# Moving the experts' row sums, a power and a refill between the engines of an attention stage

### What is the reference?

```python
# x: [8, 512, 128]
x = x + attn_a(layernorm(x))
x = x + ffn(layernorm(x))
x = x + attn_b(layernorm(x))
x = x + ffn(layernorm(x))

def attn_b(x):     # attention across the 16 heads of one token
    q = rope(x @ Wq + bq); k, v = split((x @ Wdown + bdown) @ Wup + bup); k = rope(k)
    att = softmax(einsum('bthd,btgd->bthg', q, k) / sqrt(8))
    return einsum('bthg,btgd->bthd', att, v) @ Wout + bout

def ffn(x):        # two best of 24 experts for each token, weighted by a softmax
    return sum(gate[e] * (gelu(x @ w1[e] + b1[e]) @ w2[e] + b2[e]) for e in top2(x)) + x
```

### What was edited?

Five things change in attention b. Groups 2 to 7 of the experts' results are added by TensorE (three products with the identity into a bank) and copied to X by ScalarE, where GpSimd did two additions. Of the two layernorms' deviations GpSimd keeps the power and one product; VectorE adds the epsilon and turns the sign, and forms `RSG1`. GpSimd sends a group's eight rows as four and four in two slots, before as three, three and two in three. The empty rows are issued by ScalarE at the ends of slots 0, 6, 12 and 18; before, SyncE issued them between the fetches. On VectorE the choice of the two best experts starts at the end of its slot, and part of the statistics runs one slot earlier.

```diff
 STEP_FIRST = 4
+EMPTY_AT = (0, 6, 12, 18)
...
+        psY2 = psS[1][:, :].rearrange("p (t d) -> p t d", t=GT)
...
-        def empty_rows(sp, ph, c):
+        def empty_rows(eng, ph, c):
...
-                sp.dma_start(places[e:e + 6, c * chunk:(c + 1) * chunk, :].rearrange("e (p a) w -> p e (a w)", p=P),
+                eng.dma_start(places[e:e + 6, c * chunk:(c + 1) * chunk, :].rearrange("e (p a) w -> p e (a w)", p=P),
                              XI[:, :, :].rearrange("p a w -> p (a w)").unsqueeze(1).broadcast_to([P, 6, STEP * ROW_W])
                              ).then_inc(f_empty[c], 16)
...
+
+        def add_eps(dve, n, stats, var_done, done):
+
+            dve.wait_ge(var_done, n + 1)
+            dve.tensor_scalar(stats[:, :, 0], stats[:, :, 0], -1.0, None, ALU.mult)
+            dve.tensor_scalar(stats[:, :, 1], stats[:, :, 1], EPS, None, ALU.add).then_inc(done, 1)
+
+        def power(pool, n, stats, rsd, shift, eps_done, power_done, done):
+
+            pool.wait_ge(eps_done, n - GROUPS + 1)
+            pool.tensor_tensor(rsd, stats[:, :, 1], NHALF[:, :], ALU.pow).then_inc(power_done, 1)
+            pool.wait_ge(power_done, n - GROUPS + 1)
+            pool.tensor_tensor(shift, stats[:, :, 0], rsd, ALU.mult).then_inc(done, 1)
+
+        def group_power(pool, n, par):
+
+            group = slice(par * GT, (par + 1) * GT)
+            power(pool, n, MEAN[:, group, :], RSD[:, group], SHIFT[:, group], f_eps, bf_pow, f_rstd)
+
+        def route_power(pool, n):
+            wait(pool, r_xg, n)
+            wait(pool, r_xadd, n)
+            power(pool, n, MEG, RSG[:, :], SHG[:, :], r_eps, br_pow, r_rstd)
 
...
-        def keep_more(pool, n):
-
-            wait(pool, r_xadd, n)
-            pool.wait_ge(r_rstd, n + 1)
-            pool.tensor_scalar(RSG1[:, :], RSG[:, :], 1.0, None, ALU.add).then_inc(r_more, 1)
+        def keep_more(dve, n):
+
+            wait(dve, r_xadd, n)
+            dve.wait_ge(r_rstd, n + 1)
...
                 if ph == 0:
                     fetch(sp, ph, g, 1)
-                    if 1 <= g <= GROUPS // 2:
-                        sp.wait_ge(f_refill, 2)
-                        empty_rows(sp, 1, g - 1)
                 if ph == 1 and g >= SEND_LAG:
                     send_group(g - SEND_LAG)
...
             def slot(T, s, g):
                 if exists(T + 1):
                     products(T + 1, (s + 1) % RING)
-                if s % GT == 0:
-                    if 1 <= g + 1 < GROUPS:
-                        group_deviation(pool, GROUPS + g + 1, (g + 1) % 2)
-                    if routed(g - 2):
-                        route_numbers(pool, GROUPS + g - 2, g % 2, GT * (g - 2))
-                    if 2 <= g + 2 < GROUPS:
-                        combine(pool, 0, g + 2, g % 2)
+                if s % GT == 0 and 1 <= g + 1 < GROUPS:
+                    group_power(pool, GROUPS + g + 1, (g + 1) % 2)
+                if s % GT == 3 and routed(g - 1):
+                    route_power(pool, GROUPS + g - 1)
+                if s % GT == 0 and routed(g - 2):
+                    route_numbers(pool, GROUPS + g - 2, g % 2, GT * (g - 2))
                 if s % GT == 1 and routed(g - 3):
                     route_settle(pool, GROUPS + g - 3)
-                if s % GT == 3 and routed(g - 1):
-                    wait(pool, r_xadd, GROUPS + g - 1)
-                    route_deviation(pool, GROUPS + g - 1)
-                    keep_more(pool, GROUPS + g - 1)
-                if s % GT > 0 and routed(g - 3):
-                    rows = (((0, 0), (0, 1), (1, 0)), ((1, 1), (2, 0), (2, 1)), ((3, 0), (3, 1)))[s % GT - 1]
+                if s % GT in (1, 2) and routed(g - 3):
+                    rows = [(t, k) for t in range(2 * (s % GT) - 2, 2 * (s % GT)) for k in range(2)]
                     route_send(pool, GROUPS + g - 3, (g - 3) % 2, rows)
 
-            group_deviation(pool, GROUPS, 0)
+            group_power(pool, GROUPS, 0)
             over_eights(slot)
...
                 if half == 0:
                     pe.wait_ge(b_p2, T + 1)
                     wait(pe, b_wv, T - 1)
+                    if s % GT == 3 and T // GT + 3 < GROUPS:
+                        pe.wait_ge(f_done, T // GT + 4)
                 for v in range(half * H // 2, (half + 1) * H // 2):
                     mm = pe.matmul(psS[s % 2][:, 0:D], IDF[:, :], PROD2[s % 2][:, v, :, :], start=(v == 0), stop=(v == H - 1))
                 if half == 1:
                     mm.then_inc(b_sum, 1)
+
+            def gather(m, T):
+
+                y = YC[:, 2 + m % 2]
+                pe.wait_ge(f_yc[0][m % 2], (m - m % 2) * 16 + 32)
+                wait(pe, b_wv, T - 1)
+                for i, rows in enumerate((y[:, 0], y[:, 1], tiles_at(X, GT * m, GT))):
+                    mm = pe.matmul(psY2, IDF[:, :], rows, start=(i == 0), stop=(i == 2))
+                mm.then_inc(f_gather, 1)
 
             def slot(T, s, g):
...
+                if s % GT == 3 and 2 <= g + 3 < GROUPS:
+                    gather(g + 3, T)
...
+            def gathered(m):
+
+                act.wait_ge(f_gather, m - 1)
+                act.wait_ge(f_done, m)
+                act.activation(tiles_at(X, GT * m, GT), psY2, ACT.Copy).then_inc(f_done, 1)
...
+                if s % GT == 3 and 2 <= g + 3 < GROUPS:
+                    gathered(g + 3)
+
+            def slot_end(T, s, g):
+                slot(T, s, g)
+                if T in EMPTY_AT:
+                    act.wait_ge(f_refill, 2)
+                    empty_rows(act, 1, EMPTY_AT.index(T))
 
             normalize(0, 0, 0)
-            over_eights(slot)
+            over_eights(slot_end)
 
...
                     dve.tensor_reduce(ATT[:, s % 2], PROD[:, s % 2], AX.X, ALU.add).then_inc(b_att, 1)
-                if s % GT == 2 and routed(g - 2):
-                    route_top(dve, GROUPS + g - 2, 0)
...
                     dve.reciprocal(ARS[:, V % 2, :], ASUM[:, :]).then_inc(b_rs, 1)
-                if s % GT == 2 and routed(g - 2):
-                    route_top(dve, GROUPS + g - 2, 1)
...
                     dve.wait_ge(f_done, g + 3)
+                    dve.wait_ge(b_xs, max(GT * (g + 1), 0))
                     for i in range(6):
                         group_stats(dve, GROUPS + g + 2, GT * (g + 2), g % 2, i)
+                    add_eps(dve, GROUPS + g + 2, MEAN[:, g % 2 * GT:g % 2 * GT + GT, :], f_var, f_eps)
+                if s % GT == 1 and routed(g - 1):
+                    dve.wait_ge(b_x, GT * (g - 1) + 2)
+                    route_stats(dve, GROUPS + g - 1, GT * (g - 1), 0)
                 if s % GT == 2 and routed(g - 2):
-                    for i in range(2, 6):
+                    for i in range(6):
                         route_top(dve, GROUPS + g - 2, i)
                 if s % GT == 2 and routed(g - 1):
                     dve.wait_ge(b_x, GT * g)
-                    for i in range(6):
+                    for i in range(1, 6):
                         route_stats(dve, GROUPS + g - 1, GT * (g - 1), i)
+                    add_eps(dve, GROUPS + g - 1, MEG, r_var, r_eps)
+                if s % GT == 0 and routed(g - 2):
+                    keep_more(dve, GROUPS + g - 2)
```

More of the change, by code:

```diff
@@ L188, in hybrid_layer @@
         r_more = sem("r_more")
+        f_gather = sem("f_gather")
+        f_eps = sem("f_eps")
+        r_eps = sem("r_eps")
+        bf_pow = sem("bf_pow")
+        br_pow = sem("br_pow")
         r_xg = sem("r_xg")
@@ L411, in empty_rows @@
             if c == GROUPS // 2 - 1:
-                sp.dma_start(places[:, TOKENS:REGION, :].rearrange("e p w -> p e w")[:, 0:NE],
+                eng.dma_start(places[:, TOKENS:REGION, :].rearrange("e p w -> p e w")[:, 0:NE],
                              XI[:, 0:1, :].broadcast_to([P, NE, ROW_W])).then_inc(f_empty[c], 16)
                 if ph == 0:
-                    sp.dma_start(rows_in[DUMMY:DUMMY + P, :], XI[:, 0, :]).then_inc(f_empty[c], 16)
+                    eng.dma_start(rows_in[DUMMY:DUMMY + P, :], XI[:, 0, :]).then_inc(f_empty[c], 16)
         def emptied(eng, ph, c):
@@ L606, in route_rows @@
                 dve.tensor_copy(POS[:, par, :, :], POSF[:, :, :]).then_inc(r_pos, 1)
-        def keep_more(pool, n):
-            wait(pool, r_xadd, n)
-            pool.wait_ge(r_rstd, n + 1)
-            pool.tensor_scalar(RSG1[:, :], RSG[:, :], 1.0, None, ALU.add).then_inc(r_more, 1)
+        def keep_more(dve, n):
+            wait(dve, r_xadd, n)
+            dve.wait_ge(r_rstd, n + 1)
+            dve.tensor_scalar(RSG1[:, :], RSG[:, :], 1.0, None, ALU.add).then_inc(r_more, 1)
         def keep_scaled(act, n, T0):
@@ L872, in combine @@
             eng.tensor_tensor(y[:, 0], y[:, 0], y[:, 1], ALU.add).then_inc(f_ysum, 1)
-            eng.wait_ge(f_ysum, n + 1)
+            eng.wait_ge(f_ysum, 2 * ph + g + 1)
             eng.tensor_tensor(x, x, y[:, 0], ALU.add).then_inc(f_done, 1)
@@ L1135, in attb_dve @@
                 group_stats(dve, GROUPS, 0, 0, i)
```

(1 more changed line is left out.)

### What does the profiler show before the change?

One profiled execution on the slowest core, in us unless ns is written; L12 is line 12 of the kernel. 1 busy time (PEld: TensorE's weight loads), 2 busy tenths in 40 slices (PEclk: granted clock), 3 DMA queues, 4 the chain that ended last, 5 costly groups with the idle time before them and its releaser, 6 DMA issues.

```text
span 1273.6 us, 28863 instructions
## 1 busy us (share of the span) xinstructions
PE 1009.2 (79%) x9560; PEld 788.0 (62%) x9560; DVE 745.8 (59%) x2060; ACT 701.0 (55%) x2110; POOL 757.3 (59%) x1122
## 2 busy tenths in 40 slices
PE   2798988888889863999994588877888733999991
PEld 0455554555445532999993366656767633999991
DVE  1477777777677832444443377767886842444444
ACT  1377876767667641555552355655665532555560
POOL 6754555756556235565654567769987653655561
PEclk9999999989999985999997589888987866999996
DMA  7999970000000003566675999930000003766767
GB/s 262 389 389 389 319 254 11 13 8 12 15 12 13 11 17 114 161 193 206 189 200 211 388 389 390 372 75 11 18 11 18 18 30 110 194 195 196 197 181 198
DMA packets 121850, 203.15 MB, mean 160 GB/s; under 512 B 13281, under 2 KB 67225, under 8 KB 121575
## 3 DMA queue, kind: packets, MB, share of 16 engines
q1 hardware_dynamic: 107750, 182.25, 44.1%
q0 software_dynamic: 9728, 16.95, 3.9%
q10 hardware_dynamic: 4224, 2.10, 0.6%
HBM read 76.72 MB, written 127.65 MB: 160 GB/s over the span
## 4 chain that ended last, share of the span: by engine, by line
PE 29%; POOL 23%; issue 18%; SPq 11%; DVE 11%; ACT 3%; DMA 2%; POOLq 1%; another core or an unknown queue 0%; ACTq 0%; DVEq 0%
POOL rows_out L781 13%; SPq L408 6%; PE bank L983 5%; SPq L718 5%; PE bank L1326 4%; PE bank L1365 4%; PE bank L1286 3%; POOL SETTLE L780 3%; POOL rows_in L637 2%; PE bank L1307 2%; PE bank L1281 2%; DMA PT<-rows_out 2%; DVE NMP L1521 2%; PE bank L1344 2%; DVE NMP L1517 1%
## 5 line engine op out<-in xcount | busy, mean ns | idle before, releaser
L806 ACT ACTIVATE QT<-bank,B 128x128 f32<-128x128 f32 x704 | 201.6, 369 | 184.6 <-PE bank L829 105.6
L1464 ACT ACTIVATE PT<-bank 128x512 f32<-128x512 f32 x320 | 187.6, 601 | 75.5 <-PE bank L1307 72.9
L781 POOL DMA_INDIRECT rows_out<-Y,XI x176 | 174.7, 993 | 89.9 <-POOL SETTLE L780 81.7
L829 PE MATMUL bank<-XIT,PT 128*128 128x128 f32 x1408 | 191.6, 280 | 2.4 <-DVE XIT L882 1.3
L840 PE MATMUL bank<-W,QT 128*128 x1408 | 187.3, 276 | 1.3 <-ACT QT L806 1.3
L829 PEld LDWEIGHTS bank<-XIT,PT 128*128 128x128 f32 x1408 | 174.1, 195 | 4.9 <-issue 2.4
L924 POOL TENSOR_TENSOR PT<-PT 128x512 f32<-128x512 f32 x128 | 157.2, 1261 | 31.7 <-ACT PT L1026 30.7
L840 PEld LDWEIGHTS bank<-W,QT 128*128 128x128 f32 x1408 | 171.9, 192 | 1.7 <-issue 1.6
L637 POOL DMA_INDIRECT rows_in<-XG,POS x128 | 126.8, 991 | 49.8 <-issue 36.2
L1326 PE MATMUL bank<-KT,QT 48*128 48x384 bf16 (+3 forms) x512 | 122.8, 311 | 7.4 <-DVE PX L1519 2.3
L1519 DVE TENSOR_REDUCE PX<-bank 128x4 f32<-128x512 f32 x128 | 88.1, 690 | 65.6 <-PE bank L1307 64.8
(11 more groups left out here) (195 smaller groups left out, 2060.4 us busy)
## 6 DMA issues: line engine op xcount, KB each, us to landing
rows_in<-XI SPq DMA_DIRECT2D x32, 3120.0 KB, 30.3
PT<-in_w_dram SPq DMA_DIRECT2D x176, 256.0 KB
XI<-rows_in SPq DMA_DIRECT2D x176, 65.0 KB
W<-in_w2pack_dram SPq DMA_DIRECT2D x4, 1536.0 KB, 14.8
PT<-rows_out SPq DMA_DIRECT2D x24, 256.0 KB, 6.4
rows_in<-XI SPq DMA_DIRECT2D x2, 1560.0 KB, 32.0
rows_out<-Y,XI POOLq DMA_INDIRECT x176
X<-in_h_dram SPq DMA_DIRECT2D x8, 256.0 KB, 4.9
```

The costliest lines, as they stand in the source:

```text
L781: pool.indirect_dma_start(out=rows_out, out_offset=bass.IndirectOffsetOnAxis(ap=XI_I[:, u, D + 1:D + 2], axis=0), in_=Y[:, u % 4, :], in_o ...
L806: a = act.activation(HT[:, u % 2, c, :], psH[u % 2][:, c * P:(c + 1) * P], ACT.Gelu, bias=B1[:, bass.ds(e * FC + c, 1)])
L829: mm = pe.matmul(psH[u % 2][:, c * P:(c + 1) * P], W1[:, u, c * P:(c + 1) * P], XIT[:, u % 2, :], start=True, stop=True)
L1464: act.activation(PT[:, m % PT_SLOTS, :], psB[m % 2][:, :], ACT.Exp, scale=float(D) ** -0.5).then_inc(exp_done, 1)
```

### How fast was the old version?

| what | value |
|---|---|
| median of three runs | 1270.15 us (1269.64 to 1270.7) |
| the profiled execution | 1275.34 us |
| its span | 1273.6 us |

### Did it help?

Slower: a run takes 4.3% more time than it did.

The changed kernel took 1327.97 us (median of ten runs, 1315.69 to 1334.58), the kernel before 1271.12 us beside it (1267.59 to 1278.43). The ratio is 1.0427, with a 95% interval of 1.0389 to 1.0466: slower by some 54 us. The profiled execution has a span of 1333.4 us. Attention b holds all of it: from the first reduction over products to the last it takes 366.6 us (705.6 to 1072.2), before 305.6 us (702.6 to 1008.2).

What follows compares the result with a forecast made beforehand. Attention b: first half waiting for transfers, second bound by GpSimd with VectorE close behind. Some 55 us of gains less about 46 us of loss from ScalarE's holds made a 9 us gain: 1261 us, range 1236 to 1282 us.

Steps and rivals of the forecast that it cites:

- fetches that no longer queue behind the empty rows: Attention b, first half: GpSimd's waits for fetches behind the empty rows in SyncE's queue go, up to 32 us gained.
- the router's later place in VectorE's order: Attention b, second half: choosing experts after the tile's own work saves about 5 us in seven groups, half counted, some 18 us.
- GpSimd's smaller load: Attention b: GpSimd loses two additions and small operations, about 4 us a group; VectorE's load lets perhaps 10 us through.
- the row sums on TensorE and ScalarE: Attention b: adding the experts' rows on these engines costs a few microseconds, in slots with room.
- ScalarE's held issues: Attention b: issuing the empty rows holds ScalarE four times, some 68 us together, of which about 46 us come back as loss.
- buffers of one tile: Attention b: these buffers hide perhaps 5 us of each of ScalarE's four holds.
- The prediction's own case for the other side: Attention b: no hold hidden, GpSimd's and VectorE's paces unchanged; 68 us of hold against 55 of gains, about 1283 us.

### Why was the prediction wrong?

The forecast was a gain of 9 us, 1261 us: 55 us of gains (32 for fetches that no longer queue behind the empty rows, 18 for the router's later place in VectorE's order, 10 for GpSimd's smaller load, less a few for the row sums on TensorE and ScalarE), less 46 us of loss from ScalarE's held issues. Measured were 1327.97 us against 1271.12 us, a ratio of 1.0427, some 54 us slower.

**The main cause of the slowdown is ScalarE's hold at four places of its program.** It issues four pieces of 3120 KB in line, the queue takes two at once, and the engine stands 12.0 to 15.0 us until the fourth is in, 53.3 us in the stage. With the same pieces issued one per slot, each in about 0.4 us, the ratio to the kernel before fell from 1.0427 to 0.9998, some 54 us; with the sums back on GpSimd the same step was worth 0.0467, some 60 us.

**The holds: mechanism right, size too small.** The prediction took the 15.06 us that SyncE once needed for four pieces for ScalarE's, 68 us in all, and let buffers of one tile hide about 5 us of each (68 less four times 5 is 48; it has 46). The holds were shorter, 53.3 us, but in all nothing was hidden: they cost 54 to 60 us. GpSimd stood 12.71 us behind a hold of 12.0 us, because ScalarE's next exponentials come before the copies that GpSimd waits for. The granted clock of TensorE was 0.69 to 0.76 in stretches with a hold; without one it was 0.78 to 0.96.

**The single step that failed most: "TensorE's and ScalarE's sums cost a few microseconds in slots with room".** Moving the experts' row sums there cost 24 us net, GpSimd's relief already counted (1.0427 for the changed kernel, 1.0241 with only the sums put back on GpSimd), and 29 us with the pieces issued one per slot. Both engines had room by busy time (ScalarE was busy for 94.86 of 162 us in the second half before, TensorE for 129.87), but TensorE's sum was put at the end of its slot, and ScalarE's program has the copy of it before the next tile's exponentials. ScalarE waited 35.1 us in six groups for it, and GpSimd, freed of two additions a group, waited for ScalarE: 153.6 us, and 98.5 us with the sums back. The work was moved from GpSimd to two engines whose order every next tile stands behind; how the cost divides between them stays open.

**The gains, 60 us without the sums' few, were 29.** With the pieces issued one per slot and all the rest of the change in place the ratio is 0.9998: no gain is left. With the sums on GpSimd as well it is 0.9774, about 29 us gained. Of that, the split of the deviation, the sends and VectorE's order gave about 11 us (ratio 1.0325 with the refill alone moved to ScalarE, 1.0241 with these added, both with the holds). The prediction counted 18 us for the logits and 10 us for GpSimd's relief, the two additions among it, which stay on GpSimd in this comparison. The wait for logits did shrink, from 36.6 us in seven groups to 12.0 us in six, but the time behind it went to other waits. What is left for the freed fetches is then some 18 us of the 32 forecast; this is a difference, not a measurement of its own. The 11 us need not come out the same without the holds: with the refill alone moved, the wait for logits had grown to 63.2 us. GpSimd's waits for fetches themselves are gone in every run with the fetches freed.

**The prediction's own case for the other side** (nothing of the 68 us of hold hidden, 1283 us) named the right cause, but kept the 55 us of gains beside it. With gains of zero it would have been 1338 us.

### What carries over to other kernels?

A transfer that is issued from a computing engine takes its place in that engine's program, and large ones in line hold it as long as the queue is full: here two went in at once, the third and fourth held ScalarE for 12 to 15 us, and one per slot cost 0.4 us each. Price work that moves to an engine with idle time by what stands behind it in that engine's order, not by its busy share: sums that take TensorE 2.8 to 5 us a group cost the kernel 24 to 29 us over six groups. And a wait taken from one engine is a gain only up to the next engine's pace, so removed waits should not simply be added up: here 60 us of them were worth 29 us.

### What did the runs show of the hardware?

Issue times on one queue are far apart for equal transfers: 0.38 and 0.57 us for the first two pieces of 3120 KB, 3.0 to 5.5 us for the third, 7.7 to 10.3 us for the fourth, on ScalarE. The Trainium skill, "DMA: Bandwidth & Descriptors", section "Issuing engines are not separate DMA queues", holds that issuing from several engines saves only the time it takes the sequencer to start a transfer, which it calls usually small beside the transfer. Here that time was not small, 7.7 us and more where a piece moves in an estimated 8.2 us, and it moved from SyncE, which computes nothing, to ScalarE, which it held for 53.3 us.
